# Feed-forward layer-norm moments gathered behind the last scan, deviations in three batches, and a new order of work at both ends

## The chip, the cores and the metric

The kernel runs on one NeuronCore of a Trainium2 chip. The time is device time in microseconds for one launch. The times of before are 1591.13, 1592.81 and 1593.46 us, median 1592.81.

## What is computed

Sixteen sequences of 512 tokens with 128 channels go through four residual layers, each behind its own layer norm (cut from the reference):

```python
x = x + scan_block(_layernorm(x), ...)     # conv, silu, 16 states x 256 channels scanned over 512 tokens, W_out
x = x + experts(_layernorm(x), ...)        # 8 experts, gate from projection residuals, top 2
x = x + attention(_layernorm(x), ...)      # latent attention, 16 heads, rope, causal softmax
x = x + feed_forward(_layernorm(x), ...)   # ternary weights: silu(a)*b, gelu, gelu, out

def _layernorm(x, axis=-1, eps=1e-05):
    m = jnp.mean(x, axis=axis, keepdims=True)
    v = jnp.var(x, axis=axis, keepdims=True)
    return (x - m) / jnp.sqrt(v + eps)
```

The mean, the variance and 1/sqrt(v + eps) of the fourth norm are what the change is about. They need nothing but the output of the third layer.

## The kernel before, in words

The residual x of all sequences stays in SBUF (`x_res`), a sequence being four tiles of 128 tokens x 128 channels. The program has two phases. Phase one runs layers 1 to 3 of all sequences as one software pipeline. Phase two runs the feed-forward layer of all sequences, and its weights take the room of phase one's.

Every engine runs its instructions in the order in which they were written, and semaphores order the engines among each other. That order is the heart of the kernel. The work of each engine is cut into **strands**: one per stage and sequence, each a generator that yields between its segments (`dve_scans` has 32 segments per sequence, one for each scan; `pe_scores` and `act_scores` have 20). `in_order` (line 306) merges an engine's strands: it always emits the segment with the lowest place. A place (`place`, line 298) is

```python
period * b + times[k] + shift      # shift only for the first three and last three sequences
shift = EDGES[name][at] + (times[k] - times[0]) * (EDGES[name] + [0] * 6)[6 + at] / 1000
```

with times from the table `TIMES` (nanoseconds, one per segment), a period of 72,390 for phase one and 35,011 for phase two, and `EDGES` with twelve numbers per strand: a shift for each of the sequences 0, 1, 2, 13, 14, 15 and a stretch for each. So sequences 3 to 12 repeat one steady pattern, and the ends have patterns of their own. A place only orders the segments of one engine; it is no time at which anything starts.

The work per sequence in phase one:

- Scan block. VectorE (DVE) runs 32 scans of 128x512 (`dve_scans`, line 695) on decays from ScalarE (ACT, line 680); GpSimd (POOL) sums the 16 states (lines 713, 719, 722); DVE does the convolution (`dve_s_head`, lines 625 to 638), y (line 739) and the residual add (line 743); TensorE (PE) does the projections (lines 566, 572, 754).
- Experts. PE computes the projection residuals (line 775), ACT squares them (line 823), DVE reduces and gates (`dve_g_sums` line 859, `dve_g_gate` to line 925), PE multiplies the experts (line 808), DVE and POOL weigh them (lines 943 to 971).
- Attention. Queries and keys go into stacked rows by DMA on the SP queue (`stacks` from `parts` and from `rest`); PE makes scores (`pe_scores`, line 1146), ACT exponentiates them (`act_scores`, line 1162), POOL masks (line 1194), PE multiplies by the values (line 1215). DVE scales by the reciprocal sums and adds to x (`dve_t_out`, line 1270). Scores of sequence 14 go in turn to two double banks, those of 15 to three, the others to one (`score_rooms`, line 1120).
- The moments of the fourth norm. `dve_f_moments(b)` (line 1307) calls `dve_moments` (line 484): one segment of four bn_stats (line 494) and four bn_aggr (line 497). In the order it stands one to a sequence, behind `dve_t_out(b)`. `act_f_rstd(b)` (line 1442) calls `act_rstd` (line 499): Ln (line 506) and Exp (line 508) on the four variances, giving 1/sqrt. Results are kept in `f_stats`.

At the seam, DVE converts the weights of phase two (`dve_f_first`, cast at line 1521), and the first two sequences are normalised, turned and multiplied ahead of the rest. `phase_one_over` (line 1852) makes phase two's engines wait for the last x and the last 1/sqrt. In phase two `dve_f_norm` (line 1748) subtracts and scales (line 1759); PE multiplies in lines 1588 to 1665, ACT and DVE do the activations, and DVE compares weights to derive a flag of the ternary form (`dve_f_compare`, lines 1530 and 1532) beside them.

Of the kernel before, what the change touches and what calls it, by code (L numbers as in the profile page):

```python
# [11 lines left out]
ACT = mybir.ActivationFunctionType  # L12
# [4 lines left out]
NT = SEQ // P  # L17
# [34 lines left out]
STATE_BUFFERS = 10  # L52

# [8 lines left out]
    "act_f_first": [78952, 89796],  # L62
# [3 lines left out]
    "act_f_rstd": [279204],  # L66
# [3 lines left out]
    "act_g_setup": [26854, 40416, 80139, 120107, 147310],  # L70
# [38 lines left out]
    "dve_setup": [-114367, -55441, -8480, -1650, 2251, 2968, 5567],  # L109
# [4 lines left out]
    "pe_bound": [242319],  # L114
    "pe_f_a": [19729, 29135, 37319, 41023],
    "pe_f_first": [72077, 97174],
    "pe_f_flags": [235071],
# [7 lines left out]
    "pe_g_setup": [-87310, 3369, 32109, 71642, 103072, 109537],  # L125
# [6 lines left out]
    "pe_setup": [-789152],  # L132
    "pe_t_out": [262803, 264803],
    "pe_t_proj": [154157, 161356, 168520, 174781, 178354, 181912],
    "pe_t_setup": [-26821, -16528, 80681],
# [9 lines left out]
    "pool_setup": [-170368],  # L145
# [5 lines left out]
    "sp_loads": [-82917],  # L151
    "sp_rows": [331794, 331794, 334901, 361248, 361248, 378292],
    "sp_weights": [257696],
}
EDGES = {
    "act_decays": [7568, 394, -194, 597, -79, 126, -17, -8, 5, 0, 10, 0],
    "act_f_a": [0, -7949, 1040, -612, -9002, 1300, -388, 523, 130, 22, 239, 296],
    "act_f_first": [-452, -3614, 1979, 26633, -11689, -2275, -219, 623, 0, -695, 842, 1060],
    "act_f_h1": [3823, -432, 5930, 13452, -3548, 2163, 239, -11, 29, -704, 338, -518],
    "act_f_h2": [5470, 7374, 0, 0, -9587, 0, 92, 0, 0, -151, 294, -281],  # L160
    "act_f_out": [19158, -5444, -2201, -23689, 2494, 70, -131, 0, -934, 133, 0, -690],
    "act_f_rstd": [0, 1349, -1656, 22147, 1304, -911, -903, 34, -950, 827, 1732, -917],
    "act_f_turned": [27372, -7297, -18468, -946, 1556, -3796, 778, -754, -144, 451, 0, 1389],
    "act_g_gate": [229, 1795, 79, 768, -69, 350, -299, -9, -51, -45, 0, -28],
    "act_g_rstd": [629, -796, -2989, -1268, -493, 553, 102, -14, -617, -1, 1524, 596],
    "act_g_setup": [-29318, -23285, -6201, 6034, 0, 0, -579, 1136, 0, 46, 2030, 454],
    "act_g_squares": [2363, 770, -927, -1355, 0, -687, 7, -8, -50, 79, 0, -55],
    "act_g_turned": [671, -1146, -2422, 553, -3062, 220, -20, 325, -657, -59, -40, 2085],
    "act_g_xn": [404, -915, -2037, 0, -1426, -255, -376, 134, 1514, -265, 130, 10],
    "act_inputs": [9564, 1125, 5161, 0, 728, 1525, 7, -17, -167, -90, 0, -91],  # L170
    "act_nums": [-503, -593, 0, -631, 0, -8741, 23, 2, -7, 6, 0, -404],
    "act_s_head": [886, 0, -11167, -415, -473, -265, -198, -189, 233, 0, -1, 0],
    "act_s_rstd": [79, -39043, -21295, 4927, -1825, -7871, 1917, -391, -950, -236, 0, 747],
    "act_s_turned": [-9912, -6612, -3910, 47, 786, 0, -299, 120, 1255, 0, 19, -130],
    "act_s_xn": [0, -1475, 14393, -566, 4560, 5185, -42, 0, 137, 306, -194, -27],
    "act_scores": [589, -197, -610, 33, 1470, 2164, -13, 0, 11, 0, -46, -226],
    "act_setup": [34039, -9082, 1776, -2178, 15457, -287, 273, -160, -57, 1391, -935, 196],
    "act_t_proj": [-1828, 134, -57, -74, -2902, -5216, 0, -104, 0, 0, -256, -44],
    "act_t_rstd": [-1400, 217, 434, 1409, 880, -1914, -759, -179, 1431, -950, -865, 1110],
    "act_t_setup": [-20137, 700, -19329, -17010, -9268, -5317, -255, -914, -654, 696, 0, 165],  # L180
    "act_t_turned": [0, 388, 738, -687, 893, 0, 886, 109, 183, 0, -499, -38],
    "act_t_xn": [1998, -215, 0, -331, 842, -1866, -76, 2942, -950, -561, 0, 70],
    "dve_bound": [19518, 2332, -1296, 4142, 9519, 49782, 0, 623, 612, 311, 308, 42],
    "dve_f_a": [-14665, 1574, -2059, 57, -14458, 1131, 87, -385, -42, 89, -10, 0],
    "dve_f_compare": [7539, 0, 29000, 7533, 0, 36269, -166, -207, 363, 0, 0, -302],
    "dve_f_first": [-36655, -34430, -16038, 14199, -7008, 3793, -950, -900, -614, 547, -582, 102],
    "dve_f_flags": [-3290, -2263, -792, 5721, 9410, -1143, 266, -5, 1057, 14, 0, 1289],
    "dve_f_h1": [0, 0, 7557, 6738, 669, -1040, 105, 13, 32, 22, -89, 372],
    "dve_f_h2": [180, 2776, -2165, 11901, -6938, 17667, 441, 457, 0, -108, -15, 0],
    "dve_f_moments": [-691, -686, -2063, 16255, 6176, -65, 1145, 2118, -143, -587, 0, 699],  # L190
    "dve_f_norm": [-23461, 2332, -50671, -596, -938, 4943, 23, -152, 1549, 140, 0, -172],
    "dve_f_out": [9635, -1044, 12341, -1445, 38666, 9112, -83, 0, 377, 0, -14, 0],
# [1822 lines left out]
```

## Time and profile before

| | us |
|---|---|
| median of three runs | 1592.81 |
| the profiled execution, its own time | 1591.1 |
| its span, first to last instruction | 1589.5 |
| time around the span | 1.6 |
| PE busy | 1461.0 (92%) |
| DVE busy | 1357.1 (85%) |
| ACT busy | 1241.9 (78%) |
| POOL busy | 1235.7 (78%) |

The mean granted clock of TensorE is 0.964 of full speed. A share is a mean over stages that are limited in different ways: the pipeline fills for some 200 us, runs steadily to about 1,040 us, drains until 1,226 us, and the rest is phase two. So the views that matter are those of one stretch: busy time by stretch, the chain of waits inside a stretch, and what each engine waited for in it.

### The profile page before, as it was taken

What the parts mean: (1) busy time and instruction counts of PE and PEld (TensorE: products, weight loads), DVE (VectorE), ACT (ScalarE), POOL (GpSimd) and SP (SyncE); (2) the same over time, 40 slices, a digit from 0 to 9 for tenths busy, and PEclk for the clock granted to TensorE, in tenths of its full rate; (3) what the DMA queues carried; (4) which work ended last, traced back from release to release, by engine and by line L of the source; (5) the groups of instructions that cost most, each with busy time, mean ns of one, the idle gap of its engine ahead of it and who ended that gap; (6) DMA issues with size and microseconds to landing.
All of it is one profiled execution on the core that took longest, in us unless ns stands there. A gap on an engine that the chain in (4) does not pass through costs nothing.

```text
span 1589.5 us, 23772 instructions
## 1 busy us (share of the span) xinstructions
PE 1461.0 (92%) x7687; PEld 783.9 (49%) x7687; DVE 1357.1 (85%) x2518; ACT 1241.9 (78%) x2144; POOL 1235.7 (78%) x1219
## 2 busy tenths in 40 slices
PE   5356799999999999999999999999998999999997
PEld 2123344444444444444444444444444778788875
DVE  5999899999999999999999999996423788988763
ACT  6776799999999999999999999995565555455542
POOL 5988899999999999999999999997233555555552
PEclk8577899999999999999999999999999999999999
DMA  5000000000000000000000000002100000000000
GB/s 159 0 0 1 20 1 21 7 15 21 1 21 2 20 14 9 20 1 21 4 18 21 1 21 1 21 12 77 27 21 1 1 1 14 14 14 14 15 14 29
DMA packets 14688, 27.59 MB, mean 17 GB/s; under 512 B 3981, under 2 KB 4566, under 8 KB 14042
## 3 DMA queue, kind: packets, MB, share of 16 engines
q1 hardware_dynamic: 14554, 25.98, 5.9%
q8 instruction: 62, 1.02, 0.3%
q14 instruction: 72, 0.59, 0.1%
HBM read 9.20 MB, written 4.19 MB: 8 GB/s over the span
## 4 chain that ended last, share of the span: by engine, by line
PE 47%; ACT 19%; DVE 13%; issue 9%; POOL 8%; DMA 3%; SPq 1%; ACTq 0%; POOLq 0%; DVEq 0%
PE bank L1146 11%; PE bank L1639 6%; PE bank L1615 6%; ACT state_fast L680 5%; PE bank L808 5%; DVE state_fast L695 5%; ACT prob_fast L1162 5%; PE bank L1215 4%; POOL sum_fast L719 3%; DMA stacks_fast<-parts_fast 3%; ACT bank L823 2%; PE bank L754 2%; PE bank L1659 2%; PE bank L1593 2%; PE bank L1588 1%
## 5 line engine op out<-in xcount | busy, mean ns | idle before, releaser
L695 DVE TENSOR_TENSOR_SCAN state_fast<-state_fast,bank 128x512 f32<-128x512 f32 x512 | 590.4, 1198 | 3.3 <-ACT bank L662 1.9
L719 POOL TENSOR_TENSOR sum_fast<-sum_fast,state_fast 128x512 f32<-128x512 f32 x384 | 480.6, 1277 | 8.9 <-DVE state_fast L695 7.7
L1162 ACT ACTIVATE prob_fast<-bank 128x1024 f32<-128x1024 f32 x320 | 325.4, 1020 | 80.6 <-PE bank L1146 56.6
L1146 PE MATMUL bank<-stacks_fast 64*128 64x512 f32 (+3 forms) x2048 | 360.8, 462 | 26.0 <-DMA stacks_fast<-parts_fast 15.0
L680 ACT ACTIVATE state_fast<-chan_all_kept,neg_a_fast 128x512 f32<-128x512 f32 x512 | 341.7, 715 | 2.5 <-POOL sum_fast L713 2.5
L1146 PEld LDWEIGHTS bank<-stacks_fast 64*128 64x128 f32 x2048 | 171.9, 186 | 232.0 <-ACT prob_fast L1162 113.2
L1194 POOL TENSOR_SCALAR_AFFINE_SELECT prob_fast<-prob_fast 128x512 f32<-128x512 f32 x256 | 169.7, 676 | 106.3 <-ACT prob_fast L1162 106.2
L1828 POOL TENSOR_TENSOR cell_a_fast<-th_fast,cell_a_fast 128x512 fp32r<-128x512 f32 x64 | 90.6, 1416 | 116.7 <-ACT cell_a_fast L1700 116.5
L1215 PE MATMUL bank<-prob_fast,v_ext_fast 128*32 128x512 f32 (+3 forms) x2048 | 169.3, 440 | 2.4 <-POOL prob_fast L1194 2.4
L808 PE MATMUL bank<-we_t_fast,xnt_g_fast 128*128 128x512 f32 x256 | 139.5, 640 | 3.3 <-DVE own_fast L953 2.1
L775 PE MATMUL bank<-resid_m_fast,xnt_g_fast 128*128 128x512 f32 x256 | 129.7, 626 | 8.0 <-DVE gate_fast L859 5.4
L1615 PE MATMUL bank<-cell_a_fast,w_all_fast 128*128 128x512 f32 x512 | 128.3, 394 | 0.6 <-POOL cell_a_fast L1828 0.6
L1639 PE MATMUL bank<-cell_b_fast,w_all_fast 128*128 128x512 f32 x512 | 127.8, 394 | 0.0
L1215 PEld LDWEIGHTS bank<-prob_fast,v_ext_fast 128*32 128x32 f32 x2048 | 50.3, 108 | 121.3 <-issue 81.3
L1615 PEld LDWEIGHTS bank<-cell_a_fast,w_all_fast 128*128 128x128 f32 x512 | 96.5, 189 | 22.7 <-issue 1.4
L1639 PEld LDWEIGHTS bank<-cell_b_fast,w_all_fast 128*128 128x128 f32 x512 | 95.2, 188 | 20.5
L859 DVE TENSOR_REDUCE gate_fast<-bank 128x4 f32<-128x512 f32 x128 | 82.9, 674 | 14.7 <-ACT bank L823 14.2
L1736 ACT ACTIVATE full_fast<-bank,sh_kept 128x512 f32<-128x512 f32 x64 | 43.8, 689 | 61.0 <-PE bank L1639 39.2
L1700 ACT ACTIVATE cell_a_fast<-th_fast 128x512 fp32r<-128x512 f32 x64 | 40.3, 630 | 64.1 <-DVE th_fast L1783 63.9
L713 POOL TENSOR_TENSOR sum_fast<-state_fast 128x512 f32<-128x512 f32 x64 | 86.5, 1365 | 0.0
L775 PEld LDWEIGHTS bank<-resid_m_fast,xnt_g_fast 128*128 128x128 f32 x256 | 44.6, 192 | 76.0 <-DVE gate_fast L859 47.1
L823 ACT ACTIVATE bank<-bank 128x512 f32<-128x512 f32 x128 | 71.1, 576 | 9.8 <-PE bank L775 9.7
(218 smaller groups left out, 2607.9 us busy)
## 6 DMA issues: line engine op xcount, KB each, us to landing
stacks_fast<-parts_fast SPq DMA_DIRECT2D x128, 64.0 KB
stacks_fast<-rest_fast SPq DMA_DIRECT2D x128, 32.0 KB
out_x<-f_out_fast SPq DMA_DIRECT2D x16, 256.0 KB, 2.0
x_res_kept<-in_x SPq DMA_DIRECT2D x1, 2048.0 KB, 14.0
chan_all_kept<-in_h_t SPq DMA_DIRECT2D x2, 1024.0 KB, 8.5
x_res_kept<-in_x SPq DMA_DIRECT2D x1, 1024.0 KB, 9.6
chan_all_kept<-in_w_t SPq DMA_DIRECT2D x3, 256.0 KB, 3.0
x_res_kept<-in_x SPq DMA_DIRECT2D x2, 256.0 KB, 3.0
```

The lines of the kernel that those rows point to most:

```text
L680: act.activation(self.state(b, i)[:], self.chan(b, ct)[1], ACT.Exp, scale=self.neg_a[:, i:i + 1]).then_inc(self.a_decay.sem)
L695: dve.tensor_tensor_scan(h[:], h[:], self.banks[0][:], 0.0, ALU.mult, ALU.add).then_inc(self.v_scan.sem)
L719: pool.tensor_tensor(part[:], part[:], self.state(b, i + 1)[:], ALU.add).then_inc(self.p_sum.sem)
L775: pe.matmul(banks[3 + half][:], xnt[:, k * P:(k + 1) * P], self.resid_m[:, half * 512:(half + 1) * 512], start=True, stop=True).then_inc(s ...
L808: pe.matmul(banks[3 + e % 2][:], xnt[:, k * P:(k + 1) * P], self.we_t[:, half * 512:(half + 1) * 512], start=True, stop=True).then_inc(sel ...
L823: act.activation(bank[:], bank[:], ACT.Square).then_inc(self.a_g_sq.sem)
L1146: ins = pe.matmul(self.scores(b, step)[:, c:c + SEQ - P * kt], rows[:, 1, h // 2, P * kt:P * kt + P], rows[:, 0, h // 2, P * kt:SEQ], star ...
L1162: act.activation(self.probs[u % 2][:, i * 1024:(i + 1) * 1024], self.scores(b, 5 * g + n)[:], ACT.Exp, scale=SCALE).then_inc(self.a_prob.sem)
L1194: pool.affine_select(out=blocks, in_=blocks, compare_op=ALU.is_ge, fill=0.0, base=0, pattern=[[0, GROUP], [1, P]], channel_multiplier=-1). ...
L1215: ins = pe.matmul(bank[32 * j:32 * j + 32, P * kt:SEQ], v_ext[:, v:v + 32], self.probs[u % 2][:, c:c + SEQ - P * kt], start=(kt == 0 and g ...
L1615: ins = pe.matmul(banks[2 + mt % 2][:], w["h1_t"][:, c:c + P], self.f_a[s][k][:, i], start=(k + i == 0), stop=(k == MT - 1 and i == parts ...
L1639: ins = pe.matmul(banks[4 + mt % 2][:], w["h2_t"][:, c:c + P], self.f_h1[s][k][:, i], start=(k + i == 0), stop=(k == MT - 1 and i == parts ...
```

## The change

- The sixteen strands `dve_f_moments(b)` become one strand of 32 segments, for each sequence one with the four bn_stats and one with the four bn_aggr. It is placed as a strand of sequence 15, at 55.7 to 384.5 us behind that sequence's origin, that is, behind the last scans. The instructions are the same ones and as many as before.
- The sixteen `act_f_rstd(b)` become one strand of six segments: an Ln and an Exp for sequences 0 and 1 (8 columns), for 2 to 14 (52 columns) and for 15 (4 columns). ACT issues 6 instructions for 32. `dve_f_norm` waits for its batch, `phase_one_over` for the last one.
- `TIMES` keeps every per-sequence strand's numbers, so the steady pattern is the same but for the moments and deviations that left it. The numbers of the one-off strands (setup, loads, weight conversion, bound, compare, flags) and all of `EDGES` are new. By the two tables the merged order, leaving the fourth norm's strands aside, differs in 53 of PE's 1101 segments in phase one, 69 of DVE's 1325, 97 of ACT's 1436, 38 of POOL's 881 and none of SP's, all of them below place 410 us or above 920 us; in phase two 36 of 239 on PE, 40 of 244 on DVE, 39 of 286 on ACT and 13 of 128 on POOL. DMAs are the same in number, size and order.

Where the gathered work stands by the new tables. On DVE: sequences 0 to 2 among the segments of `dve_g_experts(14)`, 3 behind `dve_s_out(15)`, 4 between `dve_g_norm(15)` and `dve_t_proj(14)` with half of 3, 5 to 8 among `dve_g_sums(15)`, `dve_values(13)` and the first two segments of `dve_g_gate(15)`, 8 to 10 ahead of `dve_g_experts(15)` and 10 to 11 behind its second segment, 12 ahead of `dve_t_norm(15)`, 13 behind `dve_t_out(13)`, 14 behind `dve_t_out(14)`, 15 last. On ACT: the first batch behind the fifth segment of `act_scores(13)`, the second batch's Ln behind the fifth and its Exp behind the seventh segment of `act_scores(15)`, the last batch at the end.

The diff, with the tables cut to a few lines:

```diff
+F_BATCHES = [(0, 2), (2, NSEQ - 1), (NSEQ - 1, NSEQ)]
...
-    "act_f_rstd": [279204],
+    "act_f_rstd": [53597, 53597, 197859, 204760, 359143, 420232],
...
-    "dve_f_moments": [270411],
+    "dve_f_moments": [55704, 55936, 57379, 59130, 60142, 65611, 76773, 80020, 80020, 96949, 97078, 101514, 102307,
+        103447, 103900, 104168, 104337, 117385, 117385, 118961, 118961, 128026, 130068, 130068, 145898, 145898,
+        156724, 156724, 229340, 233510, 341934, 384538],
...
-    "pe_g_setup": [-87310, 3369, 32109, 71642, 103072, 109537],
+    "pe_g_setup": [-81633, -56807, -35056, 43397, 76377, 138345],
...
 EDGES = {
-    "act_scores": [589, -197, -610, 33, 1470, 2164, -13, 0, 11, 0, -46, -226],
+    "act_scores": [0, 0, -390, -705, 5544, 891, 0, 0, 0, 7, -128, -108],
...
-    def dve_f_moments(self, b):
-        yield from self.dve_moments("f", b, self.f_stats[:, b * NT:(b + 1) * NT],
-                                    [(self.v_t_x, self.v_t_x.at(b))] + ([(self.v_f_var, self.v_f_var.at(b - 1, 7))] if b else []))
+    def dve_f_moments(self):
+
+        dve, bn, var = self.dve, self.bn["f"], self.v_f_var
+        for b in range(NSEQ):
+            yield
+            dve.wait_ge(self.v_t_x.sem, self.v_t_x.at(b))
+            if b:
+                dve.wait_ge(var.sem, var.at(b - 1, 7))
+            for k in range(NT):
+                dve.bn_stats(bn[:, k, 0:6], self.x_res[:, b * NT + k]).then_inc(var.sem)
+            yield
+            for k in range(NT):
+                dve.wait_ge(var.sem, var.at(b, k))
+                dve.bn_aggr(self.f_stats[:, b * NT + k, 0:2], bn[:, k, 0:6]).then_inc(var.sem)
...
-    def act_f_rstd(self, b):
-        yield from self.act_rstd("f", b, self.f_stats[:, b * NT:(b + 1) * NT])
+    def act_f_rstd(self):
+        act, rstd = self.act, self.a_f_rstd
+        for i, (lo, hi) in enumerate(F_BATCHES):
+            stats = self.f_stats[:, lo * NT:hi * NT]
+            yield
+            act.wait_ge(self.v_f_var.sem, self.v_f_var.at(hi - 1, 7))
+            act.activation(stats[:, :, 2], stats[:, :, 1], ACT.Ln, bias=self.eps[:, 0:1]).then_inc(rstd.sem)
+            yield
+            act.wait_ge(rstd.sem, rstd.at(0, 2 * i))
+            act.activation(stats[:, :, 2], stats[:, :, 2], ACT.Exp, scale=-0.5).then_inc(rstd.sem)
...
     def dve_f_norm(self, b, general):
...
-        dve.wait_ge(self.a_f_rstd.sem, self.a_f_rstd.at(b, 1))
+        batch = [lo <= b < hi for lo, hi in F_BATCHES].index(True)
+        dve.wait_ge(self.a_f_rstd.sem, self.a_f_rstd.at(0, 2 * batch + 1))
...
     def phase_one_over(self, eng, general):
...
-        eng.wait_ge(self.a_f_rstd.sem, self.a_f_rstd.at(NSEQ - 1, 1))
+        eng.wait_ge(self.a_f_rstd.sem, self.a_f_rstd.at(0, 2 * len(F_BATCHES) - 1))
```

## Rows read from the trace of the kernel before

**Rows 1.** Busy time by stretch: length, PE, PEld, DVE, ACT, POOL; then clock, DMA.

```profile
30.00:100.00 70.00, 35.40 (x74) 14.78 (x72) 67.12 (x80) 57.09 (x108) 67.96 (x55) 0.65 0.00 1
100.00:200.00 100.00, 65.83 (x194) 28.21 (x194) 93.73 (x167) 68.96 (x129) 80.87 (x76) 0.76 0.04 8
316.00:1036.00 720.00, 705.07 (x4032) 322.13 (x4028) 695.55 (x1355) 687.77 (x1196) 682.88 (x708) 1.00 0.06 13
1036.00:1080.00 44.00, 39.44 (x243) 17.86 (x232) 42.37 (x71) 41.26 (x74) 42.57 (x40) 1.00 0.08 19
1080.00:1220.00 140.00, 137.56 (x944) 64.56 (x943) 57.38 (x168) 82.42 (x120) 57.61 (x82) 1.00 0.11 33
1240.00:1570.00 330.00, 327.73 (x1467) 264.82 (x1466) 261.55 (x402) 167.01 (x273) 172.53 (x123) 1.00 0.03 12
```

**Rows 2.** The chain of waits in one steady period: start us, us, what.

```profile
557.99 2.04 PE bank L754 x16
...
591.35 3.48 DMA stacks_fast<-parts_fast
...
617.76 1.03 ACT prob_fast L1162
...
626.37 0.70 PE bank L754 x4
```

**Rows 3.** Instructions by line: ns min/median/max, first and last start us.

```profile
L494 DVE BATCH_NORM_STATS2 bn_f_fast<-x_res_kept x64: 259/276/295, 266.0 to 1226.7; 128x6 f32<-128x128 f32 x64
...
L506 ACT ACTIVATE f_stats_kept<-f_stats_kept,eps_kept x16: 287/288/302, 276.4 to 1227.3; 128x4 f32<-128x4 f32 x16
...
L695 DVE TENSOR_TENSOR_SCAN state_fast<-state_fast,bank x512: 1181/1195/1222, 29.1 to 1084.1; 128x512 f32<-128x512 f32 x171
```

**Rows 4.** Timelines of DVE and of ACT around one sequence's moments and deviations.

```profile
608.89 0.86 DVE L494 BATCH_NORM_STATS2 bn_f_fast<-x_res_kept 128x6 f32<-128x128 f32 x4
...
609.94 1.19 DVE L695 TENSOR_TENSOR_SCAN state_fast<-state_fast,bank 128x512 f32<-128x512 f32 x1
...
617.21 0.29 ACT L506 ACTIVATE f_stats_kept<-f_stats_kept,eps_kept 128x4 f32<-128x4 f32 x1
617.53 0.21 ACT L508 ACTIVATE f_stats_kept<-f_stats_kept 128x4 f32<-128x4 f32 x1
```

**Rows 5.** What DVE, ACT and PE waited for, 316 to 1036 us: us, times, longest.

```profile
DVE x_res_kept L1270 <- PE bank L1245: 10.9, 11, 1.3
...
ACT prob_fast L1162 <- PE bank L1146: 21.8, 35, 1.6
...
PE bank L1146 <- DMA stacks_fast<-parts_fast: 8.0, 11, 1.4
```

**Rows 6.** What DVE waited for between 29 and 190 us.

```profile
DVE chan_all_kept L638 <- PE bank L572: 1.0, 1, 1.0
...
DVE chan_all_kept L625 <- PE bank L566: 0.4, 1, 0.4
```

**Rows 7.** The chain of waits in the fill, 40 to 125 us: start us, us, what.

```profile
46.22 5.90 PE bank L566 x8
```

**Rows 8.** What ACT waited for between 1080 and 1100 us.

```profile
ACT prob_fast L1162 <- PE bank L1146: 10.9, 7, 3.0
```

**Rows 9.** Timelines of ACT, DVE, POOL and PE between 1191 and 1200 us.

```profile
1194.53 1.02 ACT L1162 ACTIVATE prob_fast<-bank 128x1024 f32<-128x1024 f32 x1 [2.01 <-PE bank L1215]
...
1194.95 0.36 DVE L497 BATCH_NORM_AGGREGATE f_stats_kept<-bn_f_fast 128x2 f32<-128x6 f32 x4
...
1195.35 3.36 DVE L1521 CAST w_all_fast<-chan_all_kept 128x512 fp32r<-128x512 f32 x5
...
1195.62 4.17 POOL L1194 TENSOR_SCALAR_AFFINE_SELECT prob_fast<-prob_fast 128x512 f32<-128x512 f32 x2 [1.80 <-ACT prob_fast L1162]
...
1199.26 0.64 PE L1215 MATMUL bank<-prob_fast,v_ext_fast 128*32 128x256 f32 x8 [1.21 <-POOL prob_fast L1194]
```

**Rows 10.** Timeline at the seam, the first matmul of phase two.

```profile
1227.94 0.70 PE L1588 MATMUL bank<-f_xnt_fast,w_all_fast 128*128 128x512 f32 x2 [2.59 <-issue]
```

More of the change, by code:

```diff
@@ L61 @@
     "act_f_a": [15827, 23645, 24061, 29653, 30684, 31454, 32214, 41094],
-    "act_f_first": [78952, 89796],
+    "act_f_first": [65313, 74296],
     "act_f_h1": [55598, 60800, 70972, 78111],
@@ new lines @@
+    "act_g_squares": [3048, 621, -659, 1681, -642, -790, -188, 0, 5, -97, 0, 0],
+    "act_g_turned": [945, 0, -617, 837, -463, -1351, 1451, 1034, 7, -893, -62, -950],
+    "act_g_xn": [1492, -1639, 217, 220, -3223, 0, -61, 569, 357, -950, 550, -100],
+    "act_inputs": [11972, 6518, 3247, -795, -185, 320, -57, -142, -143, 0, 18, -7],
+    "act_nums": [-1328, 98, -1087, -2958, -3512, -5253, 81, 10, 45, 389, 138, 689],
+    "act_s_head": [-711, -98, -10835, 270, -404, 46, -56, -189, 311, 0, 0, -14],
@@ new lines @@
+    "act_t_rstd": [3291, 297, 18, -151, 235, 0, -368, -557, -935, -342, -950, -32],
+    "act_t_setup": [462, -18602, -3161, 5358, 12806, 0, 139, 12, 348, -73, -893, 0],
+    "act_t_turned": [-3057, 254, -785, -1328, 0, 0, 676, 0, 0, 270, -2, -950],
+    "act_t_xn": [195, 879, -17, -1745, 38, -2079, -950, 1690, 146, 2108, 1385, 452],
+    "dve_bound": [-2454, 1686, 6371, 769, -20987, 20014, 189, 2463, -539, 543, -800, -950],
+    "dve_f_a": [-104122, -377, -7960, -1348, -3588, -3023, 0, 0, 0, -169, -8, 836],
@@ new lines @@
+    "pe_g_own": [-3836, 1977, -171, 551, -146, -1320, -407, -86, 315, 118, -250, 344],
+    "pe_g_residuals": [10089, -3553, -779, 0, -158, -703, -24, 2732, 20, -56, 104, 139],
+    "pe_g_setup": [44566, -7703, -49138, -6315, 539, 10910, -681, 1251, 0, 0, 1545, -548],
+    "pe_g_turn": [6166, -1922, -2554, 0, -3474, -1146, 0, 0, -328, 479, -950, 0],
+    "pe_s_head": [-3323, -3724, 776, 0, -178, 0, -8, 36, 68, -17, 0, 0],
+    "pe_s_out": [0, 810, 1227, 1153, -464, 244, -115, -270, 1264, 333, 2563, 38],
@@ new lines @@
+    "pe_s_turn": [1264, 1229, 11571, 2317, 4933, 1175, -39, 890, 0, -31, -44, -584],
+    "pe_scores": [289, -30, 303, -553, 224, 2516, -12, 0, 0, 0, 0, -9],
+    "pe_setup": [13016, -12996, 0, -14498, -6323, 1580, 767, 0, -546, -745, 0, 1191],
+    "pe_t_out": [0, -771, -315, 2112, 9347, 2688, 20, 113, -207, 0, -54, 115],
+    "pe_t_proj": [-2631, -814, -654, -71, -2028, -112, 413, 0, 0, -24, -67, 0],
+    "pe_t_setup": [921, -22932, 0, -297, 6691, 2787, 435, -833, 341, -438, 872, -590],
+    "pe_t_turn": [-5127, -1661, -903, -3055, -684, -3852, 0, -26, -886, 2047, 1561, 650],
@@ new lines @@
+    "pe_values": [-854, -708, 466, 71, 1239, 4832, 0, 21, -28, -38, 0, 24],
+    "pool_f_a": [-1316, 2863, 364, -1282, 0, 14823, 52, 340, -202, 488, -303, -312],
+    "pool_f_h1": [6641, -2018, -17, 12376, 3793, -12408, -65, -141, 0, 670, -646, 1356],
+    "pool_f_h2": [216, 0, -251, 424, 5494, 219, -260, -419, 0, 33, -645, 0],
+    "pool_g_sums": [0, -1068, -202, 379, 134, -29347, -434, 47, -438, 1393, 323, 169],
+    "pool_masks": [-996, -472, -515, 2113, -5043, 5268, 8, 0, 8, -200, 107, -267],
@@ L242 @@
+    "sp_rows": [-1917, 829, 6561, 6925, 6850, -9486, -65, -693, 339, -950, 57, 426],
+    "sp_weights": [-7470, 14197, -29347, -372, 0, 245, 1892, 29, -420, 1108, 385, 508],
 }
```

179 lines of the change are left out of this document (74 added, 105 removed).

## The prediction, made before the changed kernel ran

> **What bounds the kernel now.** The profiled execution took 1591.1 us, 1.7 below the median of 1592.81, so a sum made against it goes up by 1.7 to become a prediction of the median. One measurement can tell about 0.2% from no change, 3.2 us.
>
> I read the busy time by stretch first, because one mean over the span hides that the stretches have different limits [rows 1]. From 30 to 200 us the pipeline fills: DVE is busy 67.1 of 70 us and then 93.7 of 100 while PE is busy 35.4 and 65.8, at a mean granted clock of 0.65 and 0.76, a mixture of 1.2 and 2.4 GHz. So DVE sets the pace, mostly with scans, which run from 29.1 to 1084.1 us [rows 3]. In the steady stretch all four engines are near full: PE 705.1 of 720 us, DVE 695.6, ACT 687.8, POOL 682.9. From 1036 to 1080 the shares are 42.6 of 44 for POOL, 42.4 for DVE and 39.4 for PE. From 1080 to 1220 only PE is full (137.6 of 140) and DVE works 57.4. In phase two, 1240 to 1570, PE is busy 327.7 of 330.
>
> Four full engines don't say which one sets the period, so the next view is the chain of waits inside one period [rows 2]. The period is 626.37 - 557.99 = 68.4 us. The chain goes through PE, a nearly unbroken run of ACT, one DMA of 3.48 us from `parts` into `stacks`, and PE again, with short hops over ACT's exponentials such as the one at 617.76. DVE does not appear in it. Then the waits of the steady stretch [rows 5]: DVE waited 11 times, about once a period and a microsecond each, for PE ahead of line 1270, ACT 35 times for PE's scores, and PE for the DMA 11 times. DVE is nearly full, yet it waits for PE in every period.
>
> **What leaves the steady part.** One sequence's moments hold DVE from 608.89 to 609.94, so 1.05 us, and its deviations hold ACT from 617.21 to 617.74, so 0.53 us [rows 4]. They start at 266.0 for sequence 0 [rows 3] and come once a period: 266.0 + 11 x 68.4 = 1018.4 for sequence 11, and the next one is behind the last scan. So 12 of 16 leave the full part: 12 x 1.05 = 12.6 us of DVE and 12 x 0.53 = 6.4 us of ACT. As neither stands in the chain, I take **0** for this term. What hides it is PE's own load together with the chain through ACT and the DMA; DVE gets its microsecond back as a longer wait ahead of line 1270. If DVE set the pace after all, the gain would be up to 12.6 us, and it can't be more than PE's idle time in the stretch, 720 - 705.1 = 14.9 us. A loss is excluded here: the steady order is the same with something taken out. Nothing new is late, except that `bn_f` and `f_stats` no longer pass through each period.
>
> One spot is close. The second deviation instruction ends at 617.74 and the exponential that the chain goes through starts at 617.76 [rows 2, 4]. The chain names PE as what released it, but ACT was free only 0.02 us earlier. This makes a rival below.
>
> **The fill.** The new tables move the setup of the expert and attention weights on PE and ACT against the first sequences. By the merged order PE now does both input projections of sequence 1 ahead of the last piece of expert setup; DVE's wait of 0.4 us ahead of line 625, behind the eight matmuls of line 566, should go [rows 6, 7]. Three scans of sequence 1 now stand ahead of a convolution segment for which DVE waited 1.0 us (line 638) [rows 6]; it should go as well. Both lie where DVE sets the pace, so I take 0.4 + 1.0 = **-1.5** us. The first scan's start should not move. The bounds: all of DVE's idle time from 30 to 200 us is (70 - 67.1) + (100 - 93.7) = 9.2 us, so -9.2 at best; at worst a piece such as the one of 5.90 us in line 566 gets ahead of what DVE waits for [rows 7], +5.9. I stay near the two named waits because I can name no others that the order removes.
>
> **The drain, 1036 to 1226 us.** DVE now executes all 16 moments there, 16.8 us, where it did about 4. From 1080 to 1220 it has 140 - 57.4 = 82.6 us free [rows 1], and the pieces stand beside segments of the experts and values. Each piece can delay what queues behind it by 0.8 us (bn_stats) or 0.3 (bn_aggr). PE has 140 - 137.6 = 2.4 us of idle time there, so even a perfect order gains no more than 2.4, and the moments stay hidden as long as PE has other work queued. On ACT, each new batch puts a wait for DVE ahead of the exponentials. The first batch waits for sequence 1, behind an exponential segment of sequence 13: ACT waited 10.9 us for PE between 1080 and 1100 [rows 8], so this is covered. The second batch waits for sequence 14, with the remaining exponentials of sequence 15 queued behind it, then the masks on POOL and the value products on PE. ACT was free from 1194.53 - 2.01 = 1192.52, and the moments of 14 end at 1195.31 [rows 9]: a wait of 2.8 us, of which ACT waited 2.0 anyway, so 0.8 us plus 0.53 for the Ln and Exp, 1.3 in all. PE has three score banks for sequence 15 to work ahead into. I take **0** with bounds of -2.4 and +2.8.
>
> The casts of 3.36 us stand right behind the moments of 14, before and after. While they ran, two masks took 4.17 us on POOL, and PE then idled 1.21 us for them [rows 9]. I expect the same collision some microseconds later, so no difference. The Trainium skill, page "SBUF — State Buffer", section "Who interferes with whom", says that casts can take the port pair that DVE shares with GpSimd as an exclusive lock for a whole instruction, while a DVE instruction with one SBUF input outside those modes does not contend. By that rule the moved bn_stats would disturb no sums on POOL, and the slow masks agree with it; the sum stays as it is.
>
> **The seam and phase two.** The end of phase one hangs on the last x, four bn_stats, four bn_aggr, Ln and Exp, all of sequence 15 alone, before and after; PE idles 2.59 us there [rows 10]. Splitting the moments into two segments changes nothing with the engine empty: **0**. SP's order is untouched, no DMA moves, and POOL moves past nothing on its queue that a DMA needs. In phase two PE has 330 - 327.7 = 2.3 us of idle time; I take **-0.3** from the reordered compares. Bounds: -2.3, and +3.4, the length of the nearest block of conversion work on DVE [rows 9].
>
> The sum: 0 - 1.5 + 0 + 0 - 0.3 = -1.8 us. 1591.1 - 1.8 = 1589.3 on the scale of the profiled run, **1591.0** on that of the median.
>
> **The rivals.**
>
> *DVE sets the steady pace* (chance 0.10). For it: DVE is busy 695.6 of 720 us, and it leads from 30 to 200. Against it: it waits for PE in every period. Time: 1591.0 - 12.6 = 1578.4 in full, 1584.7 at half.
>
> *ACT sets the steady pace* (chance 0.13). If ACT's order, not PE's, holds the exponentials back, each period loses up to 0.53 us: 1591.0 - 6.4 = 1584.6. For it: the 0.02 us between the deviations and the exponential, and the run of ACT in the chain. Against it: 35 waits of ACT for PE's scores [rows 5]. Four columns cost 288 ns in Ln [rows 3], so it is the number of instructions that counts and not their width. The Trainium skill, page "VectorE: DVE Perf Modes", section "The TRN2 errata — SBUF-src ops pay a fixed extra latency per instruction", states such a fixed cost and advises wide tiles; by its figure of 224 cycles at 1.2 GHz, 26 instructions fewer would save ACT an estimated 4.9 us. The trace agrees that the price is fixed.
>
> *The fill gets slower* (chance 0.20). With the setup strands moved by tens of microseconds in their places, one piece of setup stands ahead of a projection, convolution or decay that the first sequences' scans need. The place is 40 to 125 us, the price one group like line 566's, 5.9 us at the low clock [rows 7], and it decides once DVE runs out of scans, for it has only 9.2 us of idle time to show for 170. Time: 1592.8 + 5.9 = 1598.7. Against it: in the merged order I find the waits shortened.
>
> *ACT's wait for the second batch shows* (chance 0.07). It decides if PE has used up its three score banks before ACT returns. Time: 1591.0 + 1.3 to 2.8 = 1592.3 to 1593.8, no measurable change.
>
> **How the numbers follow.** My forecast has a chance of 0.50, with its own range of 1587 to 1595. I split it 0.12 faster by over 0.2%, 0.33 within, 0.05 slower. Faster: 0.12 + 0.10 + 0.13 = 0.35. Within: 0.33 + 0.07 = 0.40. Slower: 0.05 + 0.20 = 0.25. The range has to reach both steady rivals' centres and the slow fill: 1581 to 1599 leaves out the DVE rival in full, a slow fill with a second such piece, and sums of several bounds.
>
> **What would show it.** In the profile after: no instruction of `f_stats` before 1080 us; the steady period still 68.4 us and DVE's wait ahead of line 1270 up from 1 to about 2 us a period. A period of 67.9 or 67.4 us would show the ACT or the DVE rival. The last scan should end 1 to 2 us earlier; its waits in the view of 29 to 190 us should lack lines 625 and 638. If it ends later, look for the new releaser there. Between 1190 and 1200 ACT should show a wait for line 497 of under 3 us with PE's idle time unchanged. The seam's wait should still be 2.6 us. The prediction is wrong if the steady period shortens, or if any wait of more than 3 us appears in the fill.

## The result, and the profile after

The changed kernel takes 1585.95 us (median, 1584.77 to 1587.47) against 1592.81 before: a ratio of 0.9962 with a 95% interval of 0.9951 to 0.9972, so 4.5 to 7.8 us less. The profiled execution took 1585.19 us with a span of 1583.6, 5.9 less than the span of before.

The busy time by stretch, columns as in [rows 1]:

```profile
30.00:100.00 70.00, 34.63 (x69) 15.40 (x70) 66.52 (x79) 56.70 (x111) 67.01 (x54) 0.59 0.00 1
100.00:200.00 100.00, 68.43 (x202) 28.99 (x200) 95.54 (x170) 72.68 (x135) 83.26 (x79) 0.81 0.04 8
316.00:1036.00 720.00, 705.48 (x4034) 321.94 (x4033) 686.70 (x1271) 684.01 (x1174) 682.85 (x708) 1.00 0.06 13
...
1080.00:1220.00 140.00, 136.57 (x945) 63.91 (x941) 68.21 (x263) 80.22 (x115) 54.64 (x81) 1.00 0.11 33
1240.00:1570.00 330.00, 329.07 (x1477) 265.71 (x1475) 266.88 (x399) 167.13 (x274) 175.26 (x124) 1.00 0.03 12
```

In the steady stretch DVE lost 8.9 us of work and ACT 3.8 against [rows 1], and PE did the same 705 us in the same time. DVE's 10.8 us more of work turn up between 1080 and 1220. The instructions by line confirm the move; they answer to [rows 3] (lines below 1306 have moved by 3, later ones by up to 25):

```profile
L1319 DVE BATCH_NORM_STATS2 bn_f_fast<-x_res_kept x64: 272/276/297, 1084.8 to 1223.3; 128x6 f32<-128x128 f32 x64
...
L1462 ACT ACTIVATE f_stats_kept<-f_stats_kept,eps_kept x3: 300/307/373, 1087.6 to 1223.8; 128x8 f32<-128x8 f32 x1, 128x52 f32<-128x52 f32 x1, 128x4 f32<-128x4 f32 x1
```

To see where 5.9 us went I cut every span at five marks that all kernels share: the start of the y matmuls of sequences 3 and 14, the last output matmuls of phase one (line 1245 before), the first second-layer matmul of phase two (line 1615 before), and the end. Lengths in us, good to 0.1, from the timelines of PE, one profile for each kernel (the next section describes the edits):

| kernel | start to y of 3 | y of 3 to y of 14 | to the last output matmul | seam | to the end |
|---|---|---|---|---|---|
| before | 284.1 | 754.0 | 186.1 | 16.7 | 348.7 |
| after | 282.3 | 753.3 | 185.2 | 16.5 | 346.4 |
| e1_order | 282.7 | 754.1 | 186.4 | 17.3 | 346.3 |
| e2_gather | 284.8 | 753.2 | 188.9 | 17.6 | 349.1 |
| e3_fill | 279.4 | 754.2 | 186.1 | 16.6 | 348.5 |
| e4_drain | 285.0 | 753.9 | 186.4 | 17.4 | 349.5 |
| e5_two | 285.0 | 753.0 | 186.1 | 16.1 | 347.0 |
| e6_dve2 | 287.1 | 779.2 | 185.6 | 18.5 | 348.2 |
| e7_dve4 | 287.1 | 795.4 | 188.8 | 19.7 | 348.8 |
| e8_late_casts | 284.6 | 753.0 | 185.3 | 16.7 | 349.2 |
| e9_dve1 | 280.0 | 752.7 | 185.1 | 17.4 | 346.3 |
| e10_dve2 | 281.5 | 758.4 | 185.2 | 16.6 | 347.0 |
| e11_act | 280.7 | 756.0 | 185.2 | 17.2 | 346.6 |
| e12_compare | 284.7 | 753.7 | 186.1 | 16.6 | 348.4 |

From before to after: -1.8, -0.7, -0.9, -0.2, -2.3. The ends gave it. The 0.7 of eleven steady periods lies within what kernels with the moments in place show among themselves (753.0 to 754.2). The first column differs from one execution to the next: the old start took 284.1 to 285.0 (six kernels, mean 284.7, without e6 and e7, whose extra load begins before that mark), the new one 279.4 to 282.7 (six, mean 281.1). So the first pair of profiles shows a small draw of a fill that is on average 3.6 us shorter, and that it lies near my -1.5 is chance. The third column repeats to 0.1: 186.1 in four kernels with the old drain, 185.1 to 185.2 in four with the new one.

**The steady part.** The waits of DVE from 316 to 1036 us, against [rows 5], and the one of before that answers to the first of them:

```profile
DVE state_fast L698 <- ACT state_fast L683: 12.1, 12, 1.7
DVE x_res_kept L1273 <- PE bank L1248: 9.0, 9, 1.3
```

```profile
DVE state_fast L695 <- ACT state_fast L680: 0.3, 1, 0.3
```

The freed time is in the first row: 12 waits of 1.0 us ahead of a scan, for the decays that ACT makes. Before, that wait came to 0.3 us in the whole stretch. One period shows it (timeline of DVE, after):

```profile
604.16 0.69 DVE L1273 TENSOR_TENSOR x_res_kept<-bank,x_res_kept 128x512 f32<-128x512 f32 x1 [0.96 <-PE bank L1248]
...
606.42 0.66 DVE L946 TENSOR_TENSOR g_prod_fast<-bank,gate_fast 128x512 f32<-128x512 f32 x1
607.77 1.22 DVE L698 TENSOR_TENSOR_SCAN state_fast<-state_fast,bank 128x512 f32<-128x512 f32 x1 [0.69 <-ACT state_fast L683]
```

Where the moments stood [rows 4], the scan starts 607.77 - 604.16 = 3.61 us behind the x add; before it was 609.94 - 606.05 = 3.89, with the x add at 606.05 in the same view. And the chain of waits of the changed kernel in this stretch runs on POOL (four of its pieces between 556 and 625 us; start us, us, what; "issue" is time in which the engine waited for nothing that the profile shows):

```profile
582.99 1.29 POOL chan_all_kept L730
584.28 1.28 POOL sum_fast L716 x2
585.56 1.11 issue
...
587.89 1.31 POOL sum_fast L722
```

Before, it ran through PE, ACT and the DMA [rows 2], and POOL had 8% of the chain over the whole span; now POOL has 35%, at the same period: 624.47 - 556.09 = 68.4 us from one y matmul to the next.

**The fill.** DVE's waits between 29 and 190 us, against [rows 6]:

```profile
DVE gate_fast L862 <- ACT bank L826: 1.5, 1, 1.5
DVE state_fast L698 <- ACT bank L665: 0.9, 2, 0.7
DVE g_prod_fast L946 <- PE bank L811: 0.9, 1, 0.9
DVE x_res_kept L746 <- PE bank L757: 0.8, 2, 0.5
```

The two waits that I named are gone (lines 625 and 638, now 628 and 641). So is the longest one of before, which I had not read out, 2.4 us ahead of line 1068 for PE's line 1004:

```profile
DVE v_ext_fast L1068 <- PE bank L1004: 2.4, 1, 2.4
```

New ones of 1.5 and 0.9 us took part of it back.

**The drain.** The casts and the masks, in the timelines of DVE, ACT and POOL, against [rows 9]:

```profile
1193.80 0.36 DVE L1323 BATCH_NORM_AGGREGATE f_stats_kept<-bn_f_fast 128x2 f32<-128x6 f32 x4
...
1194.20 3.36 DVE L1545 CAST w_all_fast<-chan_all_kept 128x512 fp32r<-128x512 f32 x5
...
1194.20 0.37 ACT L1462 ACTIVATE f_stats_kept<-f_stats_kept,eps_kept 128x52 f32<-128x52 f32 x1 [1.57 <-DVE f_stats_kept L1323]
...
1196.51 1.55 POOL L1197 TENSOR_SCALAR_AFFINE_SELECT prob_fast<-prob_fast 128x512 f32<-128x512 f32 x1 [2.91 <-ACT prob_fast L1165]
```

The casts are the same 3.36 us behind the moments of sequence 14, but the mask now comes 2.3 us into them and not 0.3, takes 1.55 us and not 3.6, and PE does not wait for it. PE's waits for POOL between 1080 and 1232 us, before and after:

```profile
PE bank L1215 <- POOL prob_fast L1194: 2.0, 3, 1.2
```

```profile
PE bank L1218 <- POOL prob_fast L1197: 0.7, 2, 0.4
```

ACT's wait for the second batch is 1.57 us; nothing behind it came late for PE.

**The seam and phase two** (PE's first feed-forward matmul, then PE's waits from 1237 us on):

```profile
1224.48 1.19 PE L1612 MATMUL bank<-f_xnt_fast,w_all_fast 128*128 128x512 f32 x2 [2.59 <-issue]
```

```profile
PE bank L1689 <- ACT f_y_fast L1770: 1.6, 2, 0.8
PE bank L1683 <- DVE f_out_fast L1845: 0.8, 1, 0.8
PE bank L1612 <- DVE th_fast L1799: 0.6, 2, 0.3
```

The 2.59 us are those of [rows 10]. Before, PE waited in phase two (from 1240 us on) 1.6 us for ACT and 0.9 for DVE's line 1820 as well, and besides:

```profile
PE bank L1588 <- DVE th_fast L1774: 1.5, 3, 0.6
...
PE bank L1615 <- POOL cell_a_fast L1828: 0.6, 2, 0.4
```

The waits for POOL are gone, and those for line 1799 (1774 before) fell to two short ones, the two behind the compares. These lists add up to 4.6 us before and 3.0 after; the rest of the 2.3 us I could not trace to a wait.

### The profile page after: what moved, and what is told of

The parts are those of the page before. It is cut to its first block, busy times and chain, and to the rows that moved or that the text cites. A ratio compares the mean times of both kernels' runs of the same rounds, so it can differ in the third digit from the quotient of the medians.

```text
span 1583.6 us, 23745 instructions
## 1 busy us (share of the span) xinstructions
PE 1462.1 (92%) x7687; PEld 785.3 (50%) x7687; DVE 1364.4 (86%) x2518; ACT 1237.2 (78%) x2118; POOL 1235.1 (78%) x1219
## 4 chain that ended last, share of the span: by engine, by line
POOL 35%; PE 30%; issue 19%; DVE 10%; ACT 4%; DMA 1%; SPq 0%; POOLq 0%; DVEq 0%; ACTq 0%
POOL sum_fast L722 15%; PE bank L1663 6%; PE bank L1639 6%; POOL prob_fast L1197 5%; DVE state_fast L698 4%; PE bank L1149 4%; POOL sum_fast L716 3%; POOL g_prod_fast L969 2%; PE bank L1218 2%; POOL sum_fast L725 2%; PE bank L1683 2%; PE bank L1617 2%; POOL chan_all_kept L730 2%; PE bank L1612 2%; POOL chan_all_kept L655 2%
## 5 line engine op out<-in xcount | busy, mean ns | idle before, releaser
L1799 DVE SCALAR_TENSOR_TENSOR th_fast<-th_fast,bank 128x512 f32<-128x512 f32 x64 | 43.7, 683 | 41.7 <-ACT th_fast L1718 41.6
```

## The experiments

Unless said otherwise each compares with the kernel before, run on the same chip beside it.

**Order without gathering** (e1_order)

```diff
 the kernel before
-TIMES, EDGES as before
+TIMES, EDGES of the changed kernel, but for dve_f_moments and act_f_rstd (one strand per sequence)
```

> The kernel before with all of the new tables of order, but with the moments and the deviations still one strand per sequence inside the steady periods (their own old places, sequence 13's pair moved behind its later t_out). Theory (the gain is the order at the ends, the gathered moments are worth nothing): 1586 us, within 1.5 us of the changed kernel, with the period still 68.4 us and DVE's wait ahead of the scans for ACT's decays back at about 0.3 us in 316 to 1036. Rival (taking the moments out of the steady part is what gains): back to 1590 to 1593.

Measured: 1586.32 us, ratio 0.9958 (0.9943 to 0.9973), the changed kernel's own within the interval. DVE's wait for decays in the steady stretch is 2.6 us, not the 0.3 of before but far from 12.1. So the order alone makes the gain, and the gathering none that the time can tell. By the marks it is not quite nothing: with the moments in the last period (sequence 15's scans still running) the stretch to the last output matmul takes 186.4 and not 185.2 us, in e1 and e4 alike. PE's order there is that of the changed kernel, so the two can be compared matmul by matmul: the whole 1.2 us arise at one wait. DVE has one sequence's moments ahead of an expert product, and PE waits 1.42 us for that product, 0.21 in the changed kernel (timelines of DVE and PE, e1):

```profile
1085.60 0.87 DVE L484 BATCH_NORM_STATS2 bn_f_fast<-x_res_kept 128x6 f32<-128x128 f32 x4
...
1087.43 1.13 PE L798 MATMUL bank<-we_t_fast,xnt_g_fast 128*128 128x512 f32 x2 [1.42 <-DVE g_prod_fast L933]
```

**Gathering without the order** (e2_gather)

```diff
 the changed kernel
-TIMES, EDGES of the changed kernel
+TIMES, EDGES of before, but for dve_f_moments and act_f_rstd
```

> The changed kernel with all of the old tables, only the gathered moments and the three batches of deviations keep their new places. Theory (order, not gathering): 1591 to 1594 us, no measurable change against before, the period 68.4 us and DVE waiting 12 us more in the steady stretch. Rival (gathering gains): 1586 to 1588.

Measured: 1594.8 us, ratio 1.0012 (1.0002 to 1.0022), a little slower and just outside what I expected. The steady part is the same (753.2), with 8.9 us more of waits on DVE instead of 12; the drain is 2.7 us longer. PE's order is that of before, so again matmul by matmul: 1.7 of the 2.7 us arise between 1135 and 1138 us (timelines of DVE and PE):

```profile
1135.10 0.55 DVE L1059 TENSOR_SCALAR v_ext_fast<-bank 128x384 f32<-128x384 f32 x1
...
1135.89 0.39 PE L1005 MATMUL bank<-squares_fast,sel_fast 128*32 128x512 bf16 x1 [0.60 <-DVE v_ext_fast L1060]
...
1138.10 0.64 PE L1206 MATMUL bank<-prob_fast,v_ext_fast 128*32 128x256 f32 x8 [0.86 <-POOL prob_fast L1185]
```

From 1131.71 to 1135.01 us DVE works on gathered moments and has the copy of the values (`v_ext`) queued behind them, so that it starts 1.8 us later than before (1133.34 there). PE waits 0.60 us for it and 0.86 for a mask that comes late in turn. In the changed kernel that copy starts at 1131.76, 0.6 us behind the matmuls that it copies, and PE does not wait. The second place is at the casts (timelines of DVE and ACT):

```profile
1196.28 0.87 DVE L1307 BATCH_NORM_STATS2 bn_f_fast<-x_res_kept 128x6 f32<-128x128 f32 x4
...
1197.21 3.36 DVE L1533 CAST w_all_fast<-chan_all_kept 128x512 fp32r<-128x512 f32 x5
1200.48 0.37 DVE L1311 BATCH_NORM_AGGREGATE f_stats_kept<-bn_f_fast 128x2 f32<-128x6 f32 x4
```

```profile
1200.89 0.37 ACT L1450 ACTIVATE f_stats_kept<-f_stats_kept,eps_kept 128x52 f32<-128x52 f32 x1 [3.23 <-DVE f_stats_kept L1311]
```

The casts fell between the two halves of sequence 14's moments, and ACT, in order, stood 3.23 us with sequence 15's exponentials behind it. Behind this wait PE is another 0.8 us late. This is the rival of ACT's wait, and 0.8 us is its price here; the changed kernel avoids it by the place of one segment.

**The start alone** (e3_fill)

```diff
 the kernel before
+EDGES: columns of sequences 0 to 2 new; TIMES and EDGES of the setup and load strands new
```

> The kernel before with the new shifts and stretches of sequences 0 to 2 and the new places of the setup strands and of the first loads alone. Theory: 1.8 to 2.1 us less than before, so about 1590.8, with the y matmuls of sequences 3 to 15 all about 1.9 us earlier and everything behind the last scan as before. Rival (the new start only pays with the moments gone from the steady part): no change, the lead used up by sequence 12.

Measured: 1588.89 us, ratio 0.9977 (0.9965 to 0.9988), so 1.9 to 5.6 us less, and the lead is kept to the end. The theory's direction held, its size was too small. Its profile has the y of sequence 3 at 279.4, 4.7 us earlier than before. DVE's wait of 2.4 us ahead of line 1068 (1058 there) is gone in it, too, but the 0.4 us ahead of line 625 stands as before; so it does in e9 (0.3), and these are the two shortest fills.

**The drain's order alone** (e4_drain)

```diff
 the kernel before
+EDGES: columns of sequences 13 to 15 of phase one new; the seam's strands new; moments of 13 behind its later x add
```

> The kernel before with the new shifts and stretches of sequences 13 to 15 of phase one and the new places of the seam's strands alone; moments per sequence. Theory (in the drain the gain is PE's wait for two masks that the casts held up): PE's waits for POOL between 1080 and 1226 fall from 2.0 to under 1.0 us and the time by about 1.3, to 1591.5. Rival (the drain's gain needs the gathered moments' different places): PE's waits stay at 2.0 us and the time at 1592.8.

Measured: 1592.14 us, ratio 0.9992 (0.9983 to 1.0002). PE's waits for POOL fell from 2.0 to 0.7 us as expected, but the stretch from y of 14 to the last output matmul is 186.4, not shorter than 186.1: what the masks gave, the moments in the last scans' period took, by the same 1.42 us of PE's wait as in e1. The drain's 0.9 us in the changed kernel need both, the order and the gathering. The theory was half right here.

**Phase two alone** (e5_two)

```diff
 the kernel before
+TIMES, EDGES of phase two's strands new
```

> The kernel before with the new tables of phase two alone. Theory: the stretch from the first feed-forward matmul to the end shortens by about 2.2 us, as in the changed kernel, and the time by as much, to about 1590.8; PE's waits for DVE and POOL there fall from 2.1 us to 0.6. Rival (phase two gains only because it starts from another state at the seam): no change.

Measured: 1589.18 us, ratio 0.9979 (0.9966 to 0.9992). Seam and phase two together take 363.1 us for 365.4, 2.3 less, and PE's waits for DVE's line 1774 (1764 there) are at 0.6 us as in the changed kernel.

**The compares' places alone** (e12_compare)

```diff
 the kernel before
-    "dve_f_compare": [32383, 68596, 71058, 122001, 256995, 290282],
+    "dve_f_compare": [47159, 63964, 83815, 119071, 292798, 295959],
```

> The kernel before with the new places of the weight compares on DVE in phase two alone. If the compares' places make the gain of phase two: 1.5 to 2.3 us less than before. If it is the order of the last and first sequences' matmuls, cells and norms: under 0.6 us, with PE's waits for DVE there unchanged but for the two behind the compares (0.6 and 0.3 us).

Measured: 1591.24 us, ratio 0.9987 (0.9974 to 1.0001), which the time alone can't decide. The marks can: phase two takes 348.4 us for 348.7, where the kernels with the old phase two lie between 348.2 and 349.5, and PE's waits for DVE (2.0 us) did not shrink. So phase two's gain is the order of its other strands; which of them was not tried.

**More load on DVE, moments in place** (e6_dve2, e7_dve4)

```diff
 dve_moments of the kernel before, key "f" only
+        for i in range(2):          # e7: range(4)
+            for k in range(NT):
+                dve.bn_stats(self.spare[:, i * NT + k, 0:6], self.x_res[:, b * NT + k])
```

> The kernel before with eight more bn_stats per sequence ahead of its moments, 1.6 us more of DVE in every period, into a tile that nothing reads. Theory (DVE has 24.4 us of idle time in 720, 2.3 us a period, and is not in the chain): the period stays 68.4 us and the time within 3 us of before. Rival (DVE sets the pace): 12 x 1.6 = 19 us slower.

> The same with sixteen more bn_stats per sequence, 3.1 us more of DVE in every period. Theory: this is more than the 2.3 us that are free, so the period grows by 0.8 us or somewhat more, and the time by 10 to 20 us. Rival (DVE sets the pace already): 12 x 3.1 = 38 us slower. If even this changes nothing, DVE has more room than its idle time shows.

Measured: e6_dve2 1618.02 us, ratio 1.0159 (1.0144 to 1.0175); e7_dve4 1642.05 us, ratio 1.0321 (1.0302 to 1.0339). My theory fell: eleven periods grew by 779.2 - 754.0 = 25.2 us, 2.3 us each for 1.6 us added, and by 41.4 in e7, 3.8 each for 3.1. DVE's idle time was no room at all. The chain of e6 (start, us, what) goes where that of before did not, from PE through DVE without a gap to y:

```profile
615.73 1.10 PE bank L1239 x8
...
617.47 0.68 DVE g_prod_fast L937
618.14 0.78 DVE bn_s_fast L488 x4
619.12 0.66 DVE g_prod_fast L937
619.78 1.55 DVE spare_fast L486 x8
621.33 0.77 DVE bn_f_fast L488 x4
...
638.58 1.09 DVE y_all_fast L733
639.71 1.38 PE bank L748 x10
```

Each period grew by more than was added, 2.3 us for 1.6. Most of the difference is one instruction of DVE that POOL held up, 6.8 us longer over the eleven periods together (timelines of DVE and POOL in e6; then the same instruction of before):

```profile
635.14 1.69 DVE L952 TENSOR_TENSOR x_res_kept<-own_fast,x_res_kept 128x512 f32<-128x512 f32 x1
635.00 1.28 POOL L646 TENSOR_TENSOR chan_all_kept<-chan_all_kept 128x512 f32<-128x512 f32 x1
```

```profile
622.51 0.86 DVE L958 TENSOR_TENSOR x_res_kept<-own_fast,x_res_kept 128x512 f32<-128x512 f32 x1
```

In eight of the eleven periods of e6 it starts 0.13 to 0.15 us behind an add on POOL and takes 1.68 to 1.69 us; in the eleven periods of before it took at most 0.87. So moving work on DVE also moves what it collides with.

The kernel before had the same stretch on DVE without a gap (its timeline):

```profile
606.05 0.69 DVE L1270 TENSOR_TENSOR x_res_kept<-bank,x_res_kept 128x512 f32<-128x512 f32 x1 [0.97 <-PE bank L1245]
...
625.05 1.25 DVE L739 SCALAR_TENSOR_TENSOR y_all_fast<-chan_all_kept,skip_d_fast 128x512 f32<-128x512 f32 x1
```

From the x add at 606.05 to the end of y at 626.30 no idle time is longer than 0.04 us, and the y matmul starts at 626.37 [rows 2], 0.07 us behind. It is so, to 0.02 us, in each of the ten periods whose x add lies between 263 and 881 us. The once-a-period wait ahead of the x add lies inside this loop (DVE waits there for PE, which works on what DVE gave it), so it is not spare time. The new theory: in the kernel before, the way through PE, ACT and the DMA, the way through DVE and, as the chain after suggests, POOL's own queue all took 68.4 us. Adding to one costs at once; taking from one gives nothing. For DVE the runs show both halves; no run added load to PE or POOL, so for these two only the chains speak.

**The same load with the moments gone** (e9_dve1, e10_dve2)

```diff
 dve_t_out of the changed kernel
+        for i in range(1 if 0 < b < 12 else 0):          # e10: 2
+            for k in range(NT):
+                dve.bn_stats(self.spare[:, i * NT + k, 0:6], self.x_res[:, (b - 1) * NT + k])
```

> The changed kernel with four bn_stats, which nothing reads, behind the x add of sequences 1 to 11, 0.8 us of DVE a period put back where the moments had stood. New theory (several loops tie at 68.4 us: in the kernel before DVE ran without a gap from the x add to y, so load added there costs in full, but load taken away gives nothing, since ACT's decays were no earlier): the freed microsecond is free room, so within 3 us of the changed kernel, and DVE's waits for ACT's decays fall from 12.1 us by most of 11 x 0.8. Rival (DVE sets the pace after the change as before it): 11 x 0.8 x 1.4 = 12 us slower than the changed kernel, 1.4 being what each added microsecond cost in the kernel before.

> The same with eight bn_stats, 1.6 us a period. Theory of the tie: the first 1.0 us is free and the rest costs, 11 x 0.6 x 1.4 = 9 us, with 5 to 14 allowed, over the changed kernel. Rival (DVE sets the pace): 24 us. Rival (DVE has far more room now): under 3 us.

Measured: e9_dve1 1583.7 us, ratio 0.9936 (0.9912 to 0.9961); e10_dve2 1591.35 us, ratio 0.9973 (0.9956 to 0.9991). e9 is not slower than the changed kernel: eleven periods take 752.7 us for 753.3, and the waits for decays fell by 8.3 us, about the 11 x 0.8 put in (DVE's waits in e9, 316 to 1036 us):

```profile
DVE state_fast L687 <- ACT state_fast L672: 3.8, 4, 1.0
```

In e10 they are down to 0.5 us and eleven periods take 758.4, 5.2 us more, at the low end of what the tie foretold (5 to 14) and far from 24; by the whole time the step is 1.8 us by the ratios and 5.4 by the medians. DVE's load per period, counted from the changed kernel, against the length of eleven periods: 0 us 753.3, 0.8 us 752.7, 1.05 us (before) 754.0, 1.6 us 758.4, 2.6 us 779.2. The knee lies between 1.05 and 1.6 us, and the 0.07 us between y and its matmul in the kernel before put it close to 1.05: the moments had filled the room to the brim, and their leaving emptied it.

**More load on ACT** (e11_act)

```diff
 act_nums of the changed kernel
+        for i in range(4 if 1 < b < 12 else 0):
+            act.activation(self.spare[:, i, 0:4], self.x_res[:, (b - 2) * NT, 0:4], ACT.Exp, scale=-0.5)
```

> The changed kernel with four activations of 128x4, which nothing reads, behind the last copy of line 1178's helper for sequences 2 to 11, 0.9 to 1.1 us of ACT a period. Theory of the tie: 0.5 us is free (the deviations stood there before), the rest costs in whole or in part, 0 to 7 us. If ACT alone sets the pace now: 9 to 11 us. If PE alone does: under 2 us.

Measured: 1588.06 us, ratio 0.9959 (0.9945 to 0.9974). The four took 0.48 us a period, half of what I had reckoned with, so this only puts back what the deviations had taken, and the time does not change by what it can tell. Eleven periods take 756.0 us, 2.7 more, and DVE's waits for decays rose from 12.1 to 15.6 us. That ACT has no more than a part of this half microsecond to spare is likely, but not settled.

**Later casts** (e8_late_casts)

```diff
 dve_f_setup of the kernel before, ahead of the casts
+        for k in range(3 * NT):
+            dve.bn_stats(self.bn["sgt"[k // NT]][:, k % NT, 0:6], self.x_res[:, k % NT])
```

> The kernel before with twelve bn_stats, which nothing reads, ahead of the weight casts near 1195 us, so that the casts start some 2.3 us later relative to POOL's masks. Theory (the drain's gain is a collision of casts and masks missed by a change of timing): the mask of 3.6 us is back at 0.6, PE's waits for POOL fall from 2.0 us to about 0.8 and the time by about 1.2 us. Rival (the masks are slow for another reason): a mask of over 3 us stays where it was.

Measured: 1591.33 us, ratio 0.9994 (0.9982 to 1.0006). The stretch to the last output matmul is 0.8 us shorter and PE's waits for POOL are 1.0 for 2.0 us. But the masks did not get away; three took 4.33 us (timelines of DVE and POOL):

```profile
1197.15 3.35 DVE L1513 CAST w_all_fast<-chan_all_kept 128x512 fp32r<-128x512 f32 x5
```

```profile
1197.84 4.33 POOL L1184 TENSOR_SCALAR_AFFINE_SELECT prob_fast<-prob_fast 128x512 f32<-128x512 f32 x3 [2.12 <-ACT prob_fast L1152]
```

The collision moved to another mask, for which PE, busy with scores, waited less. So the cause (a mask that starts during the casts is held up) is borne out, my expectation that 2.3 us would separate them is not.

## Why the prediction was right or wrong

The direction and the range held: the forecast was 1.8 us less, 1591.0 in a range of 1581 to 1599, and 1585.95 came. But my likeliest case had 1587 to 1595, and the gain was three to four times the forecast (6.1 us by the ratio, 6.9 by the medians). That it lies in the range is in part luck: the low end was set for the two rivals of the steady part, which did not come, and I had given a gain of over 0.2% a chance of only 0.35. By its terms:

- **The steady part, 0**: the number held (0.7 us in eleven periods, within the spread), its reason did not. I took DVE's absence from the chain of waits, and its wait in every period, for room. The chain shows one of several ways that ended together, and e6 and e7 show that DVE's had no room. What I had right was that nothing would come of it; why is that ACT's decays and POOL's queue were no earlier. The freed time came back ahead of a scan and not ahead of line 1270, as I had put it.
- **The rivals of the steady part**: the DVE rival and the ACT rival both spoke of a shorter period, and the period stayed. Each was right that its engine was at its limit; neither saw the others there.
- **The fill, -1.5**: right mechanism, size too small. Both named waits (0.43 and 1.04 us, which is the 1.5) went, and a third of 2.4 us with them, while new ones of up to 1.5 us came. The step that failed is "I can name no others that the order removes": that wait stood in the same view as the two that I took. Measured: -3.6 us on average over the kernels' profiles, -3.7 (-1.9 to -5.6) by e3. How much of that each wait gave was not tried.
- **The drain, 0**: -0.9, within the bound of -2.4. The step that failed is "the same collision some microseconds later, so no difference". How long casts of 3.4 us hold a mask depends on when it starts among them (0.3 us in it cost 3.6 us, 2.3 us in 1.55), and should have been a bound, not a zero. The other half of the 0.9 I had named without a price: that a piece of moments delays what queues behind it is what e1 (1.2 us) and e2 (1.7 us) show where the order does not keep it out of PE's way. My bounds for ACT's wait, 0.8 to 2.8, hold (1.57), and it stayed hidden, while e2 shows it at 3.23 us and at a price of 0.8. The Trainium skill, page "SBUF — State Buffer", section "Who interferes with whom", has the port pair that DVE shares with GpSimd held for a whole instruction while the other engine waits. The held-up masks here (3.6, 3.3 and 1.55 us for 0.64) agree, except that they waited for the rest of a train of five casts and not for one. The moved bn_stats agree with what it says of one SBUF input, no contention: beside them POOL's products of 128x256 and 128x128 kept their 727 and 456 ns (the same before).
- **The seam, 0**: right to 0.2 us.
- **Phase two, -0.3**: -2.3, at its bound. I priced the compares, which by e12 give nothing that the marks can tell, and left some 120 other moved segments at nothing because PE idled for only 2.3 us. The bound was the better forecast.
- **The slower fill** (0.20) did not come.
- **The fixed price of small instructions** on ACT, from the Trainium skill's page "VectorE: DVE Perf Modes", section "The TRN2 errata — SBUF-src ops pay a fixed extra latency per instruction", agrees with the trace (0.37 us for 52 columns, 0.30 for 4); the estimate of 4.9 us from it came to 4.7 (ACT's busy time, 1241.9 to 1237.2). In e11 four in a row took 0.12 each, so it is the price of an instruction that stands alone. It saved nothing: ACT worked 3.8 us less in the steady stretch at the same period.

## What to carry to other kernels

In a kernel whose engines are all over 90% busy, an engine's absence from the chain of waits says nothing about its room: look for a gapless stretch of it between two hand-overs of the loop, or add a known load and see whether the period grows. Taking work off one of several tied engines buys room, not time, and the room is worth something only to a later change that needs it. When an order is rewritten, read every wait of the stretch that sets the pace, not only those whose cause is plain, and give a narrow collision its full price as a bound. Work that is moved to where an engine is half idle still delays what stands behind it in that engine's queue: see that nothing another engine needs soon does.

## What the runs showed of the hardware

I had not expected how a train of casts holds up POOL. Five casts in a row take 3.36 us on DVE, and a mask of 0.64 us that starts among them ends only about 0.5 us behind the last one: before, from 1195.62 to about 1199.2, with the casts over at 1198.71; in e2, 3.33 us from 1197.73, casts over at 1200.57; in the changed kernel, 1196.51 to 1198.06, casts over at 1197.56. POOL did not get in between two casts in any of them.

The add of e6 shows the other direction: DVE's 128x512 add of two SBUF tiles, begun 0.14 us behind POOL's add of 1.28 us, ended 0.55 us behind it (1.69 for 0.86). Before, DVE's began first, at 622.51, and POOL's sum from 622.78 took 1.74 us, which takes 1.28 in e6 where it meets no such add. In both the later one was held up.

The fill of the same order takes up to 3.3 us more or less from one profile to another (279.4 to 282.7 us), with a mean granted clock of PE that differs there as well: from 30 to 100 us it was 0.66 in e3 and e9, the two shortest, and 0.59 to 0.61 in the other four, mixtures of 1.2 and 2.4 GHz. At the seam the clock has a smaller price: in e1 the last eight output matmuls took 1.88 us and in e2 2.08, at a mean granted clock of 0.56 and 0.50 in them, against 1.16 us at 1.00 before and after, and the seam is 0.8 to 0.9 us longer there.
